# Weights in even and odd rows: a routed feed-forward kernel with longer weight packets, ranks moved up and half a batch of the shared product moved behind the tile loop

## What was changed

1. **Even and odd rows.** A weight matrix of 256 rows is read as rows `p * 2 + k`, so that a partition's two rows lie next to each other in HBM and travel as one run. Half k then holds the even or the odd features, and so do the transposed x, the gate, the condition's output, the bias and the gated rows: PE reads those operands with a step of two elements. The expert up weights keep both halves of a matrix together (`raw13[p, e, w, k, f]`), so 8 DMAs replace 16, with rows of 1,408 bytes; the down weights come in 4 DMAs instead of 2, with rows of 2,048 bytes. The copies into the split weights read and write four runs.
2. **Ranks.** PE does `ranks(0)` before `turn_x(3)` instead of after it.
3. **Half a batch of shared down first.** Only `shared_down(0, 0)` stands ahead of `turn_rows(0)`; `shared_down(0, 1)` goes to the head of the shared products behind the loop, into a free half bank. The base additions follow: half of batch 0 before the loop, the other half and batch 1 behind it.
4. **Last batch.** The first tile of batch 3 is weighed by VectorE (two operations) instead of PE with VectorE's addition, and its diagonals are not made.
5. `WARM_BEFORE_ROWS` is 6 instead of 18.

The Pool's instructions are the same.

```diff
-WARM_BEFORE_ROWS = 18
+WARM_BEFORE_ROWS = 6
...
-        raw13 = sb("raw13", [P, E, KD, 2, F])
+        raw13 = sb("raw13", [P, E, 2, KD, F])
...
-        y_acc = [bank[1], bank[4], bank[7], bank[6]]
+        y_acc = [[bank[1][:, 0:D], bank[5][:, D:2 * D]]] + [[bank[n][:, 0:D], bank[n][:, D:2 * D]] for n in (4, 7, 6)]
...
-        cond_w_tiled = cond_w.rearrange("e (k p) o -> e p k o", p=P)
+        cond_w_tiled = cond_w.rearrange("e (p k) o -> e p k o", k=KD)
...
             for g in range(E // 2):
                 for w, src in ((0, rw1), (1, rw3)):
-                    for k in range(KD):
-                        sp.dma_start(raw13[:, 2 * g:2 * g + 2, k, w, :],
-                                     src[2 * g:2 * g + 2, k * P:k * P + P, :]
-                                     .rearrange("e p f -> p e f")).then_inc(raw13_in, 16)
+                    sp.dma_start(raw13[:, 2 * g:2 * g + 2, w, :, :],
+                                 src[2 * g:2 * g + 2].rearrange("e (p k) f -> p e k f", k=KD)).then_inc(raw13_in, 16)
...
-            for c in range(2):
-                sp.dma_start(raw2[:, :, c, :],
-                             rw2[:, c * FH:(c + 1) * FH, :].rearrange("e p d -> p e d")).then_inc(raw2_in, 16)
+            for g in range(E // 2):
+                sp.dma_start(raw2[:, 2 * g:2 * g + 2, :, :],
+                             rw2[2 * g:2 * g + 2].rearrange("e (p c) d -> p e c d", c=2)).then_inc(raw2_in, 16)
...
-                nc.scalar.copy(w_all[:, e, HI13:LO13], raw13_rows[:, e, :]).then_inc(w13_hi_ready, 1)
+                nc.scalar.copy(by_half(w_all[:, e, HI13:LO13]), raw13[:, e].rearrange("p w k f -> p k w f")).then_inc(w13_hi_ready, 1)
...
-            def base_of(b):
-                dve.wait_ge(acc_ready, b + 1)
-                x_row = x_sb[:, b].rearrange("p j d -> p (j d)")
-                nc.vector.tensor_tensor(x_row, y_acc[b][:, :], x_row, ALU.add).then_inc(base_ready, 1)
+            def base_of(b, j):
+                dve.wait_ge(acc_ready, JS * b + j + 1)
+                nc.vector.tensor_tensor(x_sb[:, b, j, :], y_acc[b][j], x_sb[:, b, j, :], ALU.add).then_inc(base_ready, 1)
...
-            base_of(0)
+            base_of(0, 0)
...
-                if E + 4 <= s < E + 4 + NT // 2:
+                if E + 4 <= s < E + 4 + NT // 2 and s - E - 4 + NT // 2 != JS * (B - 1):
                     diagonals_of(s - E - 4 + NT // 2)
-            base_of(1)
+            base_of(0, 1)
+            dve.wait_ge(acc_ready, JS * BH)
+            x_row = x_sb[:, 1].rearrange("p j d -> p (j d)")
+            nc.vector.tensor_tensor(x_row, acc_ps[1], x_row, ALU.add).then_inc(base_ready, 1)
...
-                    dve.wait_ge(weighed_ready, JS * (b - BH) + j + 1)
+                    if b == B - 1 and j == 0:
+                        dve.wait_ge(y_in[b], 16 * TOPK)
+                        for i in range(TOPK):
+                            weigh(b, i, j)
+                        continue
+                    dve.wait_ge(weighed_ready, min(JS * (b - BH) + j + 1, JS + 1))
...
-                                                   x_sb[:, b, j, k * P:(k + 1) * P], ident[:, :])
+                                                   x_sb[:, b, j, :].rearrange("p (q k) -> p k q", k=KD)[:, k, :], ident[:, :])
...
-                    last = nc.tensor.matmul(h_ps[b][m], cw_raw[:, b, k, m * P:(m + 1) * P],
+                    last = nc.tensor.matmul(h_ps[b][m], cw_raw[:, b, k, :].rearrange("p (q m) -> p m q", m=KD)[:, m, :],
...
             condition(1, 0)
             condition(1, 1)
+            ranks(0)
             pe.wait_ge(biasT_ready, 1)
             turn_x(3)
-            ranks(0)
             condition(2, 0)
...
-                    last = nc.tensor.transpose(gT_ps[j % 2][:, c * P:(c + 1) * P], gt[j % 2][:, c * FH:(c + 1) * FH],
+                    last = nc.tensor.transpose(gT_ps[j % 2][:, c * P:(c + 1) * P], gt[j % 2].rearrange("p (q c) -> p c q", c=2)[:, c, :],
...
             table()
-            for j in range(JS):
-                shared_down(0, j)
+            shared_down(0, 0)
             turn_rows(0)
...
+            shared_down(0, 1)
             for b in range(1, B):
                 for j in range(JS):
                     shared_down(b, j)
...
-                for j in range(JS):
+                for j in range(1 if b == B - 1 else 0, JS):
                     add_products(weighed_ps[b - BH][j], [(diagonal[b - BH][j][i][:, :], y_tok[:, b, i, j * D:(j + 1) * D])
```

More of the change, by code:

```diff
@@ L198, in adaln_moe_ffn @@
         sh_b = [bank[3], bank[5], bank[7]]
-        y_acc = [bank[1], bank[4], bank[7], bank[6]]
+        y_acc = [[bank[1][:, 0:D], bank[5][:, D:2 * D]]] + [[bank[n][:, 0:D], bank[n][:, D:2 * D]] for n in (4, 7, 6)]
+        acc_ps = [None] + [bank[n][:, :] for n in (4, 7, 6)]
         weighed_ps = [[bank[0][:, 0:D], bank[2][:, 0:D]], [bank[1][:, 0:D], bank[3][:, 0:D]]]
@@ L302, in adaln_moe_ffn, with by_half @@
         y_by_choice = y_dram.rearrange("(i b p j) d -> i b p (j d)", i=TOPK, b=B, j=JS)
+        def by_half(row):
+            return row.rearrange("p (k w f) -> p k w f", k=KD, w=2)
         def read_rows(queue, i):
@@ L534, in _ @@
             for b in range(BH, B):
-                act.wait_ge(acc_ready, b + 1)
-                nc.scalar.copy(acc_sb[b - BH][:, :], y_acc[b][:, :]).then_inc(acc_sb_ready, 1)
+                act.wait_ge(acc_ready, JS * (b + 1))
+                nc.scalar.copy(acc_sb[b - BH][:, :], acc_ps[b]).then_inc(acc_sb_ready, 1)
         @block.vector
@@ L815, in _ @@
                 if b == 0:
-                    dve.wait_ge(base_ready, BH)
+                    dve.wait_ge(base_ready, JS + 1)
                 for i in range(TOPK):
@@ L900, in shared_down @@
                 toks = slice(b * S + j * P, b * S + (j + 1) * P)
-                last = add_products(y_acc[b][:, j * D:(j + 1) * D],
+                last = add_products(y_acc[b][j],
                                     [(gated[0:shared_rows(c), c, toks], sh2_raw[0:shared_rows(c), c, :])
                                      for c in range(NSH)], True, True)
-                if j == JS - 1:
-                    last.then_inc(acc_ready, 1)
+                last.then_inc(acc_ready, 1)
             def ranks(part):
@@ L941, in _ @@
             for m in range(KD):
-                last = nc.tensor.matmul(bias_ps[:, m * B:(m + 1) * B], bias_rows[:, m * P:(m + 1) * P], one_hot[:, :],
+                last = nc.tensor.matmul(bias_ps[:, m * B:(m + 1) * B], bias_rows.rearrange("n (q m) -> n m q", m=KD)[:, m, :], one_hot[:, :],
                                         start=True, stop=True)
@@ L1001, in up @@
                 if j == 0:
-                    pe.wait_ge(raw13_in, 16 * 2 * KD * (E // 2))
+                    pe.wait_ge(raw13_in, 16 * 2 * (E // 2))
                     pe.wait_ge(gated_ready, len(groups))
                 products = [(hsT[j % 2][:, k * P:(k + 1) * P],
-                             raw13[:, bass.ds(e, 1), k, :, :].rearrange("p e w f -> p (e w f)")) for k in range(KD)]
-                add_products(up_ps[j % 2], products, True, True).then_inc(up_ready, 1)
+                             raw13[:, bass.ds(e, 1), :, k, :].rearrange("p e w f -> p (e w) f")) for k in range(KD)]
+                add_products(up_ps[j % 2].rearrange("p (w f) -> p w f", w=2), products, True, True).then_inc(up_ready, 1)
             def turn_gated(j):
@@ L1037, in down @@
                 if j == 0:
[L1038 removed]
+                    pe.wait_ge(raw2_in, 16 * (E // 2))
                     pe.wait_ge(base_ready, 1)
```

17 lines of the change are left out of this document (8 added, 9 removed).

## The program it belongs to

```
h      = x @ W[id] + b[id]                              # per batch
y      = silu(h @ sw1) * (h @ sw3) @ sw2                # shared part, 352 wide
scores = softmax(h @ gate_w)                            # 8 experts
w, i   = top_k(scores, 2)
for e in range(8):
    y += cw[:, e] * (silu(h @ rw1[e]) * (h @ rw3[e]) @ rw2[e])   # 176 wide
out    = x + y
```

## Baseline

| | |
|---|---|
| median of 3 runs (lowest, highest) | 119.95 us (119.51, 120.24) |
| profiled execution | 120.04 us, span 118.4 us, mean granted clock 0.971 |
| PE busy | 106.3 us (90% of the span), 624 matmuls |
| VectorE, ScalarE, Pool busy | 67.8, 52.2, 46.1 us |
| DMA | 16,737 packets, 19.08 MB, mean 161 GB/s |

### Profiler output for the unedited kernel

The page is one execution under the profiler, slowest core; times in us unless marked ns, Lnnn a source line. Parts: engine busy times, 40 slices in busy tenths (PEclk is TensorE's granted clock), DMA queues, the critical chain, the costliest instruction groups (busy, mean ns, idle before and its releaser), DMA issues.

```text
span 118.4 us, 2226 instructions
## 1 busy us (share of the span) xinstructions
PE 106.3 (90%) x624; PEld 90.0 (76%) x624; DVE 67.8 (57%) x221; ACT 52.2 (44%) x131; POOL 46.1 (39%) x62
## 2 busy tenths in 40 slices
PE   6887997706999999899999999999999999999791
PEld 4676886404678888667799989999999997888570
DVE  1044575037984199867878676577655543024951
ACT  4035575117161693255657755346555655103000
POOL 4360077730776200001653443443453635704400
PEclk9999999965699999999999999999999999999999
DMA  3899999998886257131223343241012110029843
GB/s 72 237 298 276 345 352 371 383 324 226 216 194 235 89 158 201 41 96 48 91 95 106 100 130 119 86 136 59 29 44 83 50 67 21 0 55 383 329 184 118
DMA packets 16737, 19.08 MB, mean 161 GB/s; under 512 B 2338, under 2 KB 13718, under 8 KB 16726
## 3 DMA queue, kind: packets, MB, share of 16 engines
q1 hardware_dynamic: 13302, 12.62, 35.5%
q0 software_dynamic: 1984, 4.46, 10.7%
q10 hardware_dynamic: 1440, 1.86, 4.7%
HBM read 12.64 MB, written 7.21 MB: 168 GB/s over the span
## 4 chain that ended last, share of the span: by engine, by line
PE 73%; DMA 8%; issue 6%; another core or an unknown queue 3%; POOL 3%; DVE 2%; ACTq 1%; ACT 1%; POOLq 1%; DVEq 0%
PE bank L846 52%; DMA y_area<-_out_by_choice_and_token 6%; PE bank L858 6%; PE bank L978 4%; PE bank L1013 4%; DMA _out_by_choice_and_token<-y_area,dest 2%; PE bank L876 2%; PE bank L873 1%; ACTq L306 1%; POOL _out_by_choice_and_token L406 1%; PE bank L875 1%; POOLq L287 1%; POOL cond_area L288 1%; POOL ids_bc L365 1%
## 5 line engine op out<-in xcount | busy, mean ns | idle before, releaser
L406 POOL DMA_INDIRECT _out_by_choice_and_token<-y_area,dest x23 | 23.6, 1025 | 40.7 <-DVE y_area L767 26.4
L394 POOL DMA_INDIRECT rows_by_expert<-h_area,slot x16 | 15.5, 971 | 15.9 <-DVE slot L628 11.6
L846 PE MATMUL bank<-w_all,hsT_hi 128*128 x72 | 21.6, 342 | 0.0
L846 PE MATMUL bank<-hT_area,sh_area 128*128 128x512 f32 (+1 forms) x72 | 18.7, 421 | 0.0
L846 PEld LDWEIGHTS bank<-hT_area,sh_area 128*128 128x128 f32 (+1 forms) x72 | 13.7, 193 | 4.2
L846 PEld LDWEIGHTS bank<-w_all,hsT_hi 128*128 128x128 f32 x72 | 13.0, 188 | 0.0
L761 DVE TENSOR_TENSOR y_area<-y_area,bank 128x176 f32<-128x176 f32 x23 | 7.7, 335 | 8.5 <-ACT y_area L503 4.3
L503 ACT ACTIVATE y_area<-bank 128x176 f32<-128x176 f32 x23 | 7.3, 318 | 10.1 <-PE bank L846 8.2
L846 PE MATMUL bank<-w_all,hsT_lo 128*128 x36 | 11.5, 320 | 0.0
L846 PE MATMUL bank<-raw,gT_f 88*128 x44 | 11.3, 378 | 0.0
L546 DVE TENSOR_TENSOR hsT_lo<-bank,hsT_hi 128x256 fp32r<-128x256 f32 x18 | 7.6, 423 | 6.3 <-ACT hsT_hi L499 5.5
(11 more groups left out here) (128 smaller groups left out, 198.2 us busy)
## 6 DMA issues: line engine op xcount, KB each, us to landing
h_area<-rows_by_expert SPq DMA_DIRECT2D x23, 128.0 KB
raw<-in_L_ffn_rw_dram SPq DMA_DIRECT2D x16, 176.0 KB
raw<-in_L_ffn_rw_dram SPq DMA_DIRECT2D x2, 704.0 KB
rows_by_expert<-x_area SPq DMA_DIRECT2D x8, 128.0 KB
y_area<-_out_by_choice_and_token SPq DMA_DIRECT2D x4, 256.0 KB, 4.4
y_area<-_out_by_choice_and_token ACTq DMA_DIRECT2D x4, 256.0 KB, 5.1
out_dram<-x_area SPq DMA_DIRECT2D x3, 256.0 KB, 2.1
sh_raw<-in_L_ffn_sw_dram SPq DMA_DIRECT2D x2, 352.0 KB, 5.0
```

What stands on the lines that cost most here:

```text
L394: nc.gpsimd.indirect_dma_start(out=rows_dram, out_offset=bass.IndirectOffsetOnAxis(ap=slot[:, i, t:t + 1], axis=0), in_=h_sb[:, t, :], in_ ...
L406: nc.gpsimd.indirect_dma_start(out=y_dram, out_offset=bass.IndirectOffsetOnAxis(ap=dest[:, j:j + 1], axis=0), in_=y_sb[j % NBY], in_offset ...
L846: last = nc.tensor.matmul(dst, w, v, start=start and n == 0, stop=stop and n == len(operands) - 1)
```

## A guess before measuring

It took PE's own order of work to bound the kernel, with a stall before the third ranks put down to full DMA traffic. Terms -1.35, -0.5 and -0.8 sum to -2.65: 117.4 from 120.04 us, range 111.3 to 118.9.

## Timing with the edit

New time over old: 0.990, so faster.

The changed kernel takes 119.28 us (median of 12 runs), the kernel before 120.17 on the same chip; the ratio is 0.990, 95% interval 0.985 to 0.994. It gains 1.2 us (0.7 to 1.8) of the 2.65 forecast, and the time lies above the range of 111.3 to 118.9. The profiled execution took 121.22 us with a span of 117.9 (before: 118.4). The ratio leaves out the slower executions of both kernels.

What follows compares the result with a forecast made beforehand.

Steps and rivals of the forecast that it cites:

- the term of the longer packets: Weight loads before the ranks: denser packets end full traffic sooner, so `both` comes earlier; -0.8 us, bounds 0 and -1.2.
- the stall: PE's 4.83 us of idleness before the third ranks, its signals seen late; read as a delay under full DMA traffic.
- The half batch: Six of twelve shared-down matmuls go from ahead of `turn_rows(0)` to behind the loop, which starts earlier: -1.35 us.
- The last batch: Tail: VectorE weighs one tile while PE does the other after the last rows: -0.5 us, bounds 0.3 and 0.9.
- the later of the two cases priced: Tail end at 115.7, as VectorE first ends batch 2 at 114.15, against 115.4 if VectorE is free.
- Earlier ranks, columns: `ranks(0)` before `turn_x(3)`, and PE reading operands with a step of two elements: both costed at 0.
- The rival with stepped loads: Tile loop: gated-row loads with a step take twice 122 ns, up to 5.6 us more, 123.0 us; slower had chance 0.11.
- The remaining -1.85: The half batch's -1.35 us ahead of the loop and the last batch's -0.5 us in the tail.
- The rival "the stall goes": PE's hole before the third ranks and its half clock vanish: -8.45 us, 111.6; chance 0.27 for gone or mostly gone.

Runs made afterwards that it cites:

- the pause: Changed kernel, the Pool writing 128 x 256 unread zeros behind each of its first eight scatters and waiting for them: 113.38 us, ratio 0.938.
- the kernel with the half batch alone: Kernel before with half batch behind the loop, last batch's first tile on VectorE and 6 warm matmuls; weights, packets, ranks as before: 118.65 us, ratio 0.984.
- sixteen in a row: Changed kernel with all sixteen Pool scatters held back until the slots of the last half are known: 124.12 us, ratio 1.026.
- a row of eleven: Kernel before with half batch, last batch and fewer warm matmuls, zero writes and waits behind the first five scatters only: 114.46 us, ratio 0.950.
- a row of twelve: Changed kernel with the second batch's scatters also waiting for the last half's slots, so four go first, then twelve: 120.23 us, ratio 0.994.
- the four kernels with the pause and the wait: Zero writes and waits behind eight scatters on changed kernel (113.38 us), kernel before (114.14), kernel before with half and last batch (113.35); behind five on the last (114.46).

## Afterwards

### Why the prediction was wrong

- **The step that failed is the term of the longer packets, and under it the reading of the stall.** "So I take the stall as a delay under full DMA traffic" was a coincidence, as the text said, and I priced it all the same: -0.8 for the longer packets through an earlier `both`. It was worth 0 (ratio 0.998 alone). What the runs showed in its place: PE's signals are late while the Pool's scatters are issued back to back. Cutting traffic left the delay; with the scatters moved or spread, it went at the same traffic. The trace before held two clues. The eight scatters of the earlier trace rows end at 24.75, and the last late signal of the earlier trace rows comes 1.6 us behind. And one of the late reads ran at 24.87, in a microsecond that still moved 398 GB/s: a signal came before the traffic fell.
- **The half batch was right**: 1.29 less in the chain for 1.35, no new wait, and with the last batch a ratio of 0.984 alone (0.978 to 0.990), where 1.85 of 120 is 0.985.
- **The last batch was right**: -0.60 for -0.5 from the loop's end. VectorE isn't free when the last rows land; as in the later of the two cases priced, it first ends batch 2 (at 114.34 for 114.15). It has become the limit of the tail.
- **Earlier ranks, columns: 0, as costed.** (The earlier ranks were not run alone.) The rival with stepped loads was off: 38 ns more per load, below the 58 from which it decides, and the loop took 53.04 for 52.91. The Trainium skill (SBUF — State Buffer, Door 1: The DMA port swizzle, the note on cachelines), by which this rival was off, agrees with the loop; the load itself did grow, from 122 to 160 ns. With the pause, the loops are 53.28 with steps (41.58 to 94.86) and 52.98 without, so 0.1 to 0.3 us may be their price, from one execution each.
- **The remaining -1.85 isn't all there in the changed kernel**: it gains 1.2 by the ratio. In the profile the half clock cost the shared products 0.96 us more. Where it falls differs from run to run (the 66 products took 17.63 in the kernel with the half batch alone), and the intervals of that kernel and the changed one overlap, so whether the change's other parts cost something besides is open.
- **The rival "the stall goes" was the right price for another edit**: 111.6 forecast, 113.38 measured with the pause; most of the gap is the 1.4 us wait for a shared gate, where late signals of the second eight scatters show. A pause behind those was not tried.

### What to carry to other kernels

Where a wait's releaser has no name and the producer had long been done, list what every other engine issues from the first late signal to the last, and compare the spacing of the late arrivals with theirs: 1.45 us here was near the scatters' 1.29. A row of indirect transfers on the Pool cost another engine more than itself here; a short pause between them, or fewer and single increments on the engine that is delayed, is a small edit to try. And a term of a sum that rests on a coincidence should be tried as a rival, not booked.

### What the runs showed of the hardware

- PE's semaphore increments were late by up to 5.0 us while GpSimd's indirect scatters ran 1.29 us apart, eight in a row, one passing per 1.45 us or so, and by up to 9.2 us with sixteen in a row. Those of VectorE and ScalarE were seen within 0.05 us (73 in the changed kernel), and so were GpSimd's own in the kernel with the pause. With scatters 1.59 us apart the ranks that wait for PE's increments followed their shared product without a hole. What PE's increments and the scatters share (a path, a queue) no run shows.
- The delay ended about as many times 1.45 us after the first scatter of a row as the row has scatters, eight or twelve (11.6 to 11.8 and 17.5 us, 1.45 to 1.48 a scatter), though they were issued 1.27 to 1.29 us apart.
- An increment by four was seen 2.7 us later than an increment by one in its place (26.05 and 23.39), in one execution of each.
- In a row of eleven, two scatter issues took 1.58 and 1.39 us for 0.96, beside VectorE's subtractions; in a row of twelve none did.
- The granted clock fell to 0.50 around the hole ahead of the ranks in every kernel that has it. In two kernels without that hole it fell to 0.50 as well, from about 22 to 25 us, behind 1.75 us in which PE idled just before. In the four kernels with the pause and the wait the mean granted clock of the profiled execution is 1.000.
